# Transformer blocks on eight cores: core C's stacks copied inside SBUF, a residual kept shifted, a shorter Newton step, and new turns

## The chip, the cores and the metric

The kernel runs on the 8 cores of one Trainium2 chip. Each core computes 4 of the 32 sequences with the same program; no data pass between cores. The metric is the device time in microseconds (us) of the slowest core. Per core there are five engines: TensorE (PE: matmuls and transposes), VectorE (DVE), ScalarE (ACT), GpSimd (POOL) and SyncE (SP), which here only issues transfers (DMAs). Each engine works through its own queue in order, and the queues meet at semaphores.

## The reference, cut to what matters

x is 32 x 256 tokens x 128 features. Two layers, each an attention and a feed-forward part between adaptive norms:

```
h = layernorm(x)*(1+ca)+sa ;  x = x + ga * A(h)         # A: 8 heads of 64, causal, q and k + sinusoids
h = layernorm(x)*(1+cb)+sb ;  x = x + gb * B(h)         # B: two layers, below
h = layernorm(x)*(1+ca')+sa';  x = x + ga' * C(h)       # C: 16 heads of 8, rotary, full attention
h = layernorm(x)*(1+cb')+sb';  x = x + gb' * D(h)       # D: gated, fp4 quantized, 128 -> 352 -> 128
B, each of its 2 layers, on its own residual y:
  s = shift_token(y)          # features 0..63 as they are, features 64..127 of the token before
  q, k = l2norm(s @ wq)*qs, l2norm(s @ wk)*ks, rotary with decay ; v = s @ wv
  y = y + local_attention(q, k, v, window 64) @ wo
  s = shift_token(y) ; a, g = layernorm(s) @ w1 + b1 ; y = y + (a * gelu(g)) @ w2 + b2
```

## The kernel before, in words

**Lanes and turns.** A core's four sequences are lanes a, b, c, d. Each lane runs the same list of steps: `x_in`, a norm (`tok`, `stats`, `rstd`, `normed`, `feat`, `norm_out`), core A in head pairs, `out`, a norm, B's layer 0 (`shift`, `qk`, `v`, `rnorm`, `rot`, `turn`, `pads`, core B0, `out`, `shift`, norm, `gate`, `up`, `down`), layer 1, then `x_of_B`, `C.rows`, a norm, `C.qk`, `C.v`, `C.split`, `C.stack`, core C, and D. A fifth list s quantizes D's weights, prepares the rotary tables and, on SP, loads the late weights. `TURNS` writes out for each engine in which order it takes the steps of the five lists ("b a2" is one step of b, two of a). Nothing reorders them at run time: an engine that waits in one lane's step waits for all lanes.

**The residual of B.** `yT` (128 features x 256 tokens) holds y. `shift` (DVE, lines 1345 to 1353, four times in a lane) copies its two halves of 64 rows into `shifted`, the second one column further on; `qk`, `v` and the second norm's transposes on PE read `shifted`. `out` and `down` add into `yT`; `x_of_B` adds the gated y to `xT`. `yT` is first written by ACT in `norm_out` 1, and later holds C's residual under the name `xT_c`.

**The Newton step.** `rnorm` makes 1/|q| and 1/|k| of the 32 sums of squares per token: logarithm and exponential on ACT, then a Newton step of five small DVE operations (lines 1392 to 1399), q's part with the sign turned. `rot` on POOL multiplies the keys; q's factors go into the exponential's scale. Scores leave PSUM through one DVE operation (line 1235) that adds a mask and keeps the negated maximum.

**Core C.** 16 heads of 8 features. q and k are each split into three bf16 parts (`C.split`: q on POOL, k on DVE; five dependent steps each) whose nine products make up the rows 0 to 71 of the `stacks`: bf16, [128 rows, q or k, 16 heads, 256 tokens], in the region `front`. Three more rows carry minus the maximum (in q: `neg_rows`) and ones (in k); rows 75 to 127 are zero. SP builds them: `C.rows` (line 631) loads rows 72 to 127 from DRAM, 896 KB per lane, once the lane's last `down` has been taken; `C.stack` 0 to 5 (line 640) write each part three times into a DRAM buffer `bounce`, 192 KB each, as soon as its split is done; once the six have landed, four reads (line 649, 288 KB each) bring the rows back, two for each group of 8 heads. On PE, `max` (line 770) multiplies q and k over all 128 rows for the maxima that DVE takes (line 1201), and the first one of each group waits for its group's loads; `rows` (line 780) turns the maxima into rows that SP copies into the stack (line 661, `neg_rows`), and `weights` (line 790) multiplies again for the exponentials, its first waiting for that copy. `late_weights` loads C's weights `w_c` (384 KB) and `c_rope` (512 KB) into `early`, on SP's queue behind the first lane's `C.rows`.

Of the kernel before, what the change touches and what calls it, by code (L numbers as in the profile page):

```python
# [18 lines left out]
ALU = mybir.AluOpType  # L19
# [6 lines left out]
P = 128  # L26
# [32 lines left out]
SS_SCALE = 2.0 ** 17  # L59

# [106 lines left out]
def rotary_phases(l):  # L167

    return ([("shift", 2 * l)] + [("qk", l, u) for u in range(4)] + [("v", f"B{l}", t) for t in range(NT)]
            + [("rnorm", l)] + [("rot", l, u) for u in (2, 3)] + [("turn", l, u) for u in range(4)]  # L170
            + [("pads", l)])


def geglu_phases(l):

    return [("shift", 2 * l + 1)] + norm_phases(2 + l) + [("gate", l), ("up", l), ("down", l)]


BEFORE_A = [("x_in",)] + norm_phases(0) + [("A.qk", n) for n in range(4)] + [("v", "A", t) for t in range(NT)]
# [3 lines left out]
            + [("C.qk",), ("C.v",), ("C.split",)] + [("C.stack", n) for n in range(len(C_PARTS) + CGROUPS)])  # L183
# [13 lines left out]
def lane_steps(L):  # L197
# [5 lines left out]
    return (first + BEFORE_A[:1] + mod[0] + BEFORE_A[1:] + mod[1] + core("A") + BEFORE_B0 + core("B0") + BEFORE_B1  # L203
# [7 lines left out]
def in_turns(turns, steps):  # L211

    at = [0] * len(steps)
    for n, runs in enumerate(turns.split()):
# [18 lines left out]
    ),  # L233
    "gpsimd": (
# [1363 lines left out]
```

## Time and profile before

| What | us |
|---|---|
| median of 3 runs (lowest, highest) | 449.79 (448.14, 449.97) |
| the profiled execution's own time | 447.06 |
| its span, slowest core (all eight) | 445.3 (434.7 to 445.3) |
| TensorE busy | 373.5 (84%) |
| VectorE busy | 343.1 (77%) |
| ScalarE busy | 291.4 (65%) |
| GpSimd busy | 165.0 (37%) |
| bytes moved by DMA | 22.71 MB |

The span is that of one profiled execution on its slowest core, from first to last instruction; the execution's time is a little longer. An engine's busy time leaves out waits, semaphores and the issuing of DMAs. Matmuls are pipelined, so a busy TensorE need not be at its peak. Times in the views are microseconds from the start of the span, and L770 is line 770 of the kernel.

### The profile page before, as it was taken

How to read it: one execution, taken by the hardware profiler on the slowest of the kernel's cores; microseconds unless marked ns; L12 is line 12 of the kernel's file. 1: busy time of each engine (PE TensorE's matmuls, PEld its weight loads, DVE VectorE, ACT ScalarE, POOL GpSimd, SP SyncE). 2: the span in 40 equal slices, each digit the busy share in tenths (PEclk: the TensorE clock that was granted, in tenths of full speed). 3: DMA queues.
4: the chain of work that ended last, by engine and by line, in shares of the span. 5: the costliest groups of instructions: out<-in, count | busy, mean ns of one | idle time of the engine just before them, and what ended most of it. 6: DMA issues, size and time to landing. Idle time of an engine off the chain costs nothing.

```text
span 445.3 us, 7885 instructions; the slowest of 8 cores (434.7 to 445.3 us)
## 1 busy us (share of the span) xinstructions
PE 373.5 (84%) x2433; PEld 242.4 (54%) x2433; DVE 343.1 (77%) x1163; ACT 291.3 (65%) x785; POOL 165.0 (37%) x220
## 2 busy tenths in 40 slices
PE   2889899979996998998988989388886799988556
PEld 1654656646653666665554666267564455545334
DVE  4697563996799766899989657357999899786994
ACT  1117898679887799957798989635242378885213
POOL 5002364686466832656528363436014100011000
PEclk9999999999999999999999999979998899999588
DMA  6970000000000000000000001935665720000001
GB/s 157 273 250 1 2 1 1 1 1 1 0 2 1 1 1 1 0 3 0 1 1 2 1 2 42 197 111 161 189 144 161 198 73 3 1 3 2 0 0 47
DMA packets 21756, 22.71 MB, mean 51 GB/s; under 512 B 2058, under 2 KB 19188, under 8 KB 21492
## 3 DMA queue, kind: packets, MB, share of 16 engines
q1 hardware_dynamic: 21716, 22.22, 18.6%
q8 instruction: 20, 0.33, 0.3%
q14 instruction: 20, 0.16, 0.1%
HBM read 16.87 MB, written 5.24 MB: 50 GB/s over the span
## 4 chain that ended last, share of the span: by engine, by line
PE 42%; DVE 27%; ACT 15%; DMA 7%; issue 4%; POOL 3%; SPq 2%; DVEq 0%
PE banks L881 7%; ACT back L1090 6%; PE banks L888 5%; PE banks L875 4%; PE banks L858 4%; PE banks L826 4%; DVE back L1235 4%; DMA early<-in_c_rope 3%; PE banks L807 3%; ACT front L1102 3%; PE banks L973 3%; PE banks L790 3%; DVE neg_c L1201 3%; POOL back L749 2%; ACT back L1102 2%
## 5 line engine op out<-in xcount | busy, mean ns | idle before, releaser
L749 POOL TENSOR_TENSOR back<-back,rz 128x256 f32<-128x256 f32 x96 | 71.3, 766 | 94.9 <-DVE rz L1249 94.9
L1102 ACT ACTIVATE front<-banks 128x512 f32<-128x512 f32 (+3 forms) x116 | 71.4, 643 | 47.5 <-PE banks L881 27.1
L1102 ACT ACTIVATE back<-banks 128x512 f32<-128x512 f32 (+1 forms) x120 | 56.9, 495 | 36.0 <-PE banks L790 20.1
L1235 DVE CUSTOM_DVE_ANT_0 back<-banks,masks 128x128 f32<-128x128 f32 x192 | 52.7, 331 | 20.8 <-PE banks L826 20.4
L1090 ACT ACTIVATE back<-back,bias,qk_rn 128x128 f32<-128x128 f32 (+1 forms) x128 | 64.8, 510 | 4.0 <-DVE bias L1243 3.9
L703 POOL TENSOR_TENSOR rstd<-rstd,minus_half 128x2 f32<-128x2 f32 x24 | 17.6, 731 | 100.6 <-DVE rstd L1307 100.5
L881 PE MATMUL banks<-wqkv_b,shifted 128*128 128x512 f32 x96 | 50.4, 619 | 4.2 <-DVEq L1380 2.4
L709 POOL TENSOR_TENSOR back<-back 128x512 f32<-128x512 f32 x32 | 40.5, 1276 | 17.8 <-DVE back L1376 17.8
L826 PE MATMUL banks<-front 64*128 64x128 f32 (+2 forms) x384 | 40.6, 334 | 6.1 <-ACT back L1102 5.2
L1201 DVE TENSOR_REDUCE neg_c<-banks 128x2 f32<-128x512 f32 x64 | 41.3, 684 | 5.5 <-PE banks L770 5.2
L858 PE MATMUL banks<-front 128*64 128x128 f32 (+2 forms) x384 | 37.4, 320 | 3.4 <-ACT front L1102 3.2
L826 PEld LDWEIGHTS banks<-front 64*128 64x128 f32 x384 | 26.2, 189 | 21.3 <-issue 18.1
L888 PE MATMUL banks<-hT,early 128*128 128x256 f32 x96 | 27.5, 437 | 10.0 <-DMA early<-in_c_rope 7.5
L858 PEld LDWEIGHTS banks<-front 128*64 128x64 f32 x384 | 23.3, 136 | 22.4 <-ACT front L1102 13.5
L844 PE MATMUL banks<-ident,back 128*128 128x128 f32 x96 | 27.5, 286 | 6.1 <-POOL back L749 4.0
L1090 ACT ACTIVATE back<-back,negmax 128x128 f32<-128x128 f32 x64 | 28.3, 452 | 3.0 <-DVE negmax L1235 3.0
L888 PEld LDWEIGHTS banks<-hT,early 128*128 128x128 f32 x96 | 20.0, 219 | 15.6 <-DMA early<-in_c_rope 7.9
L790 PE MATMUL banks<-front 128*128 128x256 bf16 x128 | 24.0, 284 | 4.0 <-DMA front<-neg_rows 1.9
L770 PE MATMUL banks<-front 128*128 128x256 bf16 x128 | 22.7, 286 | 4.9 <-DVE neg_c L1201 4.0
L846 PE MATMUL banks<-ident,back 128*128 128x128 f32 x96 | 26.2, 273 | 0.0
L845 PE MATMUL banks<-ident,back 128*128 128x128 f32 x96 | 26.2, 273 | 0.0
L1137 ACT ACTIVATE front<-banks 128x512 f32<-128x512 f32 x32 | 18.8, 593 | 10.6 <-PE banks L881 10.5
(157 smaller groups left out, 785.7 us busy)
## 6 DMA issues: line engine op xcount, KB each, us to landing
bounce<-back SPq DMA_DIRECT2D x24, 192.0 KB, 2.6
front<-bounce SPq DMA_DIRECT2D x16, 288.0 KB
front<-in_c_rows SPq DMA_DIRECT2D x4, 896.0 KB
wqkv_b<-in_wqkv_b SPq DMA_DIRECT2D x2, 768.0 KB
early<-in_wqkv_a SPq DMA_DIRECT2D x3, 256.0 KB, 6.5
w<-in_w SPq DMA_DIRECT2D x2, 341.0 KB
normed<-in_x SPq DMA_DIRECT2D x4, 128.0 KB, 3.9
xpos<-in_c_xpos SPq DMA_DIRECT2D x2, 256.0 KB, 6.2
```

Source lines behind the costliest of these rows:

```text
L709: g.tensor_tensor(qk_cos[L][:, u, :], qk_cos[L][:, u, :], qk_sin[L][:, u % 2, :], ALU.add).then_inc(rotary_sum[L], 1)
L749: last = g.tensor_tensor(weights, weights, rz[L][:, two, t:t + 1].broadcast_to([P, 2, cols.stop - cols.start]), ALU.mult)
L790: last = mm(ps(L, name)[:, s * T:(s + 1) * T], k[:, h, s * P:(s + 1) * P], q[:, h, :], start=True, stop=True)
L826: last = mm(ps(L, f"S{p}.{a}")[:, cols_of(core, t)], qT[L][rows, c, t * P:(t + 1) * P], kT[L][rows, c, first_key(core, t):(t + 1) * P], st ...
L844: tp(turned[:, 0:P], weights[:, 0:P], ident[:])
L858: last = mm(acc[DH * a:DH * (a + 1), s * P:(reach, T)[s]], v_ab[L][:, s, 2 * c + a, :], probsT[L][:, a, s * reach:(reach, reach + P)[s]], ...
L881: mm(ps(L, name)[:, 0:w.shape[-1]], src[:, t * P:(t + 1) * P], w, start=True, stop=True).then_inc(sem_filled(L, name), 1)
L888: last = mm(ps(L, name)[0:w.shape[-1], col:col + T], w, src, start=True, stop=True)
L1090: last = f(weights, weights, ACT.Exp, scale=scale, bias=shift[:, b, t:t + 1], accum_out=z[L][:, b, t:t + 1])
L1102: f(dst, src, func).then_inc(sem_taken(L, name), 1)
L1201: v.tensor_reduce(neg_c[L][:, C_ORDER[n], :], ps(L, name).rearrange("p (t n) -> p t n", t=NT), AX_X, ALU.max, negate=True).then_inc(sem_ta ...
L1235: last = v.tensor_tensor_reduce(pair_probs[L][:, b, mine], ps(L, name)[:, cols_of(core, t)], masks[:, 0 if core == "A" else 1, mine], -1.0 ...
```

## The change

**Stacks.** `bounce` is gone. Each `C.stack` step issues three copies from the part (128 partitions x 256 bf16) straight into 8 rows of the stack (8 x 16 heads x 256), 64 KB each: 18 per lane, all counted on one semaphore. `C.rows` loads only the three rows of ones, 24 KB; nothing writes rows 75 to 127, and the matmuls read rows 0 to 71 (max) or 0 to 74 (weights). The first `max` waits for all 19 transfers; the group of heads 8 to 15 has no wait of its own.

**The shifted form.** `yT` is no longer written by B. `norm_out` 1 (ACT), `out`, `down` and `x_of_B` (DVE) work on `shifted` in two halves each (`HALVES`), and the four `shift` steps of a lane are gone.

**Newton.** Three operations instead of five; all factors come out negative, so the masks of core B and the scale in line 1235 change sign with them.

**Turns.** `stats` 0 and its `rstd` come ahead of `x_in`, and all five orders in `TURNS` are new. On SP the first lane is now c, still followed by `late_weights`; the lanes then leave as c, a, b, d where they left as b, a, d, c.

```diff
+HALVES = [(slice(0, P // 2), slice(0, T)), (slice(P // 2, P), slice(1, T + 1))]
-BEFORE_A = [("x_in",)] + norm_phases(0) + [("A.qk", n) for n in range(4)] + ...
+BEFORE_A = norm_phases(0)[:3] + [("x_in",)] + norm_phases(0)[3:] + [("A.qk", n) for n in range(4)] + ...
...
-    STACK_DMAS = [3, 2]
+    STACK_DMAS = 1 + 3 * len(C_PARTS)
...
-                sp.dma_start(front[L][C_DATA:P, :], a["c_rows"]).then_inc(stack_loaded[0][L], 16)
+                sp.dma_start(front[L][C_DATA:CSTACK, CHEADS * T // 2:], a["c_ones"]).then_inc(stack_loaded[L], 16)
...
-                    rows = bounce[L][w, m] if w == 0 else bounce[L][w, :, m]
-                    sp.dma_start(rows.rearrange("r p n -> p r n"), parts[L][:, w, m, :].unsqueeze(1).broadcast_to(
-                        [P, 3, T])).then_inc(parts_bounced[L], 16)
-                    return
-                if n == len(C_PARTS):
-                    sp.wait_ge(parts_bounced[L], 16 * len(C_PARTS))
-                g = n - len(C_PARTS)
-                heads = slice(CGROUP * g, CGROUP * (g + 1))
-                for w in range(2):
-                    sp.dma_start(stacks[L][0:C_DATA, w, heads, :], bounce[L][w].rearrange(
-                        "a b (d h) n -> (a b d) h n", h=CHEADS)[:, heads, :]).then_inc(stack_loaded[g][L], 16)
+                for r in range(3):
+                    at = (3 * m + r, 3 * r + m)[w] * CDH
+                    sp.dma_start(stacks[L][at:at + CDH, w], parts[L][:, w, m, :]).then_inc(stack_loaded[L], 16)
...
-                if n % CGROUP == 0:
-                    g = n // CGROUP
-                    pe.wait_ge(stack_loaded[g][L], 16 * STACK_DMAS[g])
+                if n == 0:
+                    pe.wait_ge(stack_loaded[L], 16 * STACK_DMAS)
...
-                    v.tensor_tensor(yT[L][:], ps(L, name)[:, 0:T], yT[L][:], ALU.add).then_inc(y_ready[L], 1)
+                    for rows, cols in HALVES:
+                        last = v.tensor_tensor(shifted[L][rows, cols], ps(L, name)[rows, 0:T], shifted[L][rows, cols],
+                                               ALU.add)
+                    last.then_inc(y_ready[L], 1)
...
-            elif phase == "shift":
-                v.tensor_copy(shifted[L][0:P // 2, 0:T], yT[L][0:P // 2, :])
-                v.tensor_copy(shifted[L][P // 2:P, 1:T + 1], yT[L][P // 2:P, :]).then_inc(shift_done[L], 1)
...
                 v.tensor_tensor(ss, ss, y, ALU.mult).then_inc(rnorm_step[L], 1)
                 dve.wait_ge(rnorm_step[L], n + 4)
-                v.tensor_tensor(ss, ss, y, ALU.mult).then_inc(rnorm_step[L], 1)
+                v.scalar_tensor_tensor(ss, ss, 0.5, y, ALU.mult, ALU.mult).then_inc(rnorm_step[L], 1)
                 dve.wait_ge(rnorm_step[L], n + 5)
-                v.tensor_scalar(ss, ss, -0.5, 1.5, ALU.mult, ALU.add).then_inc(rnorm_step[L], 1)
-                dve.wait_ge(rnorm_step[L], n + 6)
-                v.scalar_tensor_tensor(y[:, 0:2], y[:, 0:2], -1.0, ss[:, 0:2], ALU.mult, ALU.mult)
-                v.tensor_tensor(y[:, 2:4], y[:, 2:4], ss[:, 2:4], ALU.mult).then_inc(rnorm_step[L], 1)
+                v.scalar_tensor_tensor(y, ss, -1.5, y, ALU.add, ALU.mult).then_inc(rnorm_step[L], 1)
```

## Rows read from the trace of the kernel before

**Rows 1.** The page: busy time and share by engine; the chain that ended last.
```profile
PE 373.5 (84%) x2433; PEld 242.4 (54%) x2433; DVE 343.1 (77%) x1163; ACT 291.3 (65%) x785; POOL 165.0 (37%) x220
...
PE 42%; DVE 27%; ACT 15%; DMA 7%; issue 4%; POOL 3%; SPq 2%; DVEq 0%
```

**Rows 2.** Spans and mean granted TensorE clock of the cores.
```profile
core 3: 434.7 us, clock 0.976
```

**Rows 3.** Core 0 by stretches: length; busy PE, PEld, DVE, ACT, POOL; clock, DMA share, GB/s.
```profile
25.00:275.00 250.00, 226.57 (x1463) 146.88 (x1463) 195.50 (x776) 203.86 (x584) 129.43 (x153) 0.99 0.03 9
275.00:290.00 15.00, 7.03 (x44) 5.04 (x44) 6.61 (x33) 10.88 (x32) 5.62 (x8) 0.92 0.88 180
290.00:345.00 55.00, 45.40 (x270) 32.98 (x274) 45.92 (x120) 20.31 (x47) 18.34 (x27) 0.93 0.57 154
...
405.00:445.30 40.30, 25.23 (x96) 16.04 (x94) 30.93 (x74) 11.49 (x36) 1.38 (x2) 0.78 0.05 14
```

**Rows 4.** The chain that ended last in order of time: start, us, what.
```profile
275.36 15.41 DMA early<-in_c_rope
290.81 3.76 PE banks L888 x8
...
305.36 1.94 PE banks L888 x8
...
323.92 4.30 DMA front<-neg_rows
```

**Rows 5.** SP's queue, 262 to 360 us: start, us of issuing, line, transfer.
```profile
274.41 0.34 SPq L631 DMA_DIRECT2D front<-in_c_rows  x1
...
296.17 3.39 SPq L640 DMA_DIRECT2D bounce<-back  x6
302.93 2.41 SPq L649 DMA_DIRECT2D front<-bounce  x4
```

**Rows 6.** DMA issues of core 0 with KB each and us to landing.
```profile
front<-in_c_rows SPq DMA_DIRECT2D x4, 896.0 KB
...
early<-in_c_rope SPq DMA_DIRECT2D x1, 512.0 KB, 15.4
out_x<-normed SPq DMA_DIRECT2D x4, 128.0 KB, 1.8
...
ident<-in_c_ident SPq DMA_DIRECT2D x1, 64.0 KB, 2.4
```

**Rows 7.** The same list for core 3.
```profile
early<-in_c_rope SPq DMA_DIRECT2D x1, 512.0 KB, 9.7
```

**Rows 8.** PE in order of time around the first C.qk; idle time in brackets.
```profile
290.81 3.76 PE L888 MATMUL banks<-hT,early 128*128 128x256 f32 x8 [7.50 <-DMA early<-in_c_rope]
```

**Rows 9.** Lines 640, 661 (issue ns, min/median/max) and 770 (idle before it).
```profile
L640 SPq DMA_DIRECT2D bounce<-back x24: 359/450/901, 296.2 to 348.1; - x24
...
L661 SPq DMA_DIRECT2D front<-neg_rows x8: 698/714/874, 323.9 to 389.5; - x8
...
  DMA front<-bounce: 2.1, 2
```

**Rows 10.** Groups by line on DVE: busy us, mean ns, idle before.
```profile
L1353 DVE COPY shifted<-yT 64x256 f32<-64x256 f32 x16 | 10.5, 657 | 0.2
...
L1352 DVE COPY shifted<-yT 64x256 f32<-64x256 f32 x16 | 7.3, 459 | 0.4
...
L1416 DVE SCALAR_TENSOR_TENSOR yT<-banks,columns,yT 128x256 f32<-128x256 f32 x8 | 3.8, 475 | 0.2
...
L1343 DVE TENSOR_TENSOR yT<-banks,yT 128x256 f32<-128x256 f32 x8 | 3.4, 422 | 3.7 <-PE banks L973 3.5
...
L1396 DVE TENSOR_SCALAR qk_ss<-qk_ss 128x32 f32<-128x32 f32 x8 | 2.2, 278 | 0.3
...
L1398 DVE SCALAR_TENSOR_TENSOR qk_rn<-qk_rn,qk_ss 128x16 f32<-128x16 f32 x8 | 1.4, 175 | 0.3
```

**Rows 11.** DMA queue in the stretch 295.9 to 302 us.
```profile
q1 hardware_dynamic: 2379, 1.17, 64.4%
```

More of the change, by code:

```diff
@@ L167, in rotary_phases @@
 def rotary_phases(l):
-    return ([("shift", 2 * l)] + [("qk", l, u) for u in range(4)] + [("v", f"B{l}", t) for t in range(NT)]
+    return ([("qk", l, u) for u in range(4)] + [("v", f"B{l}", t) for t in range(NT)]
             + [("rnorm", l)] + [("rot", l, u) for u in (2, 3)] + [("turn", l, u) for u in range(4)]
@@ L174, in geglu_phases @@
 def geglu_phases(l):
-    return [("shift", 2 * l + 1)] + norm_phases(2 + l) + [("gate", l), ("up", l), ("down", l)]
-BEFORE_A = [("x_in",)] + norm_phases(0) + [("A.qk", n) for n in range(4)] + [("v", "A", t) for t in range(NT)]
+    return norm_phases(2 + l) + [("gate", l), ("up", l), ("down", l)]
+BEFORE_A = norm_phases(0)[:3] + [("x_in",)] + norm_phases(0)[3:] + [("A.qk", n) for n in range(4)] + [("v", "A", t) for t in range(NT)]
 BEFORE_B0 = out_phases("A") + norm_phases(1) + rotary_phases(0)
@@ L182 @@
 BEFORE_C = (out_phases("B1") + geglu_phases(1) + [("x_of_B",), ("C.rows",)] + norm_phases(4)
-            + [("C.qk",), ("C.v",), ("C.split",)] + [("C.stack", n) for n in range(len(C_PARTS) + CGROUPS)])
+            + [("C.qk",), ("C.v",), ("C.split",)] + [("C.stack", n) for n in range(len(C_PARTS))])
 AFTER_C = [("C.tok",), ("C.norm",), ("C.out",)] + norm_phases(5) + [("D.h",)] + [("D.quant", 0, k) for k in range(4)]
@@ L394, in build @@
     rz_c = per_lane("rz_c", [P, 2 * NT, CGROUP])
-    bounce = [nc.dram_tensor(f"bounce_{L}", (2, 3, 3, CDH * CHEADS, T), BF16, kind="Internal").ap() for L in range(LANES)]
     ff_s = per_lane("ff_s", [P, 2, NT * FF // BLOCK])
@@ L441, in build @@
     k_split_step = lane_sem("k_split_step")
-    parts_bounced = lane_sem("parts_bounced")
-    stack_loaded = [lane_sem(f"stack_loaded{g}") for g in range(CGROUPS)]
+    stack_loaded = lane_sem("stack_loaded")
     neg_split_step = lane_sem("neg_split_step")
@@ L789, in core_step @@
                 for s in range(NT):
[L790 removed]
+                    last = mm(ps(L, name)[:, s * T:(s + 1) * T], k[0:CSTACK, h, s * P:(s + 1) * P], q[0:CSTACK, h, :],
                               start=True, stop=True)
@@ L1122, in phase_step @@
                 act.wait_ge(*is_filled(L, f"feat{k}"))
+                if k == 1:
+                    for rows, cols in HALVES:
+                        last = f(shifted[L][rows, cols], ps(L, "feat1")[rows, 0:T], ACT.Identity, bias=bias[rows],
+                                 scale=gain[rows])
+                    last.then_inc(sem_taken(L, "feat1"), 1)
+                    return
                 f(dst[:], ps(L, f"feat{k}")[:, 0:T], ACT.Identity, bias=bias, scale=gain).then_inc(
@@ L1415, in phase_step @@
                 dve.wait_ge(*is_filled(L, f"B{l}.y"))
-                v.scalar_tensor_tensor(yT[L][:], ps(L, f"B{l}.y")[:, 0:T], b2[:, l:l + 1], yT[L][:],
-                                       ALU.add, ALU.add).then_inc(y_ready[L], 1)
+                for rows, cols in HALVES:
+                    last = v.scalar_tensor_tensor(shifted[L][rows, cols], ps(L, f"B{l}.y")[rows, 0:T],
+                                                  b2[rows, l:l + 1], shifted[L][rows, cols], ALU.add, ALU.add)
+                last.then_inc(y_ready[L], 1)
                 v.engine_nop().then_inc(sem_taken(L, f"B{l}.y"), 1)
@@ L1422, in phase_step @@
                 dve.wait_ge(y_ready[L], 4)
-                v.scalar_tensor_tensor(xT[L][:], yT[L][:], mod_col(L, 5), xT[L][:], ALU.mult,
-                                       ALU.add).then_inc(x_ready[L], 1)
+                for rows, cols in HALVES:
+                    last = v.scalar_tensor_tensor(xT[L][rows], shifted[L][rows, cols], mod_col(L, 5)[rows],
+                                                  xT[L][rows], ALU.mult, ALU.add)
+                last.then_inc(x_ready[L], 1)
             elif phase == "C.qk":
```

43 lines of the change are left out of this document (19 added, 24 removed), and 120 rows, old and new, of the table TURNS.

## The prediction

> **What bounds the kernel now.** I read the page first. It gives TensorE (PE) 84% and VectorE (DVE) 77% of the span [rows 1], so neither bounds the whole, and the question is where PE stands idle. The table of cores comes next [rows 2]: they run the same program, yet core 3 ends 10.6 us before core 0 (445.3 - 434.7). Something that the program does not fix costs that much. The table by stretches says where [rows 3]. From 25 to 275 us PE is busy 226.57 of 250, so it is idle 23.4, spread thin. From 275 to 290 it is busy only 7.03 of 15, while the DMA engines are busy 88% of it. In 290 to 345 PE idles 9.6 more, and in the last 40.3 us 15.1 at a granted clock of 0.78, where DVE is busy 30.93: a tail of dependent steps.
>
> The chain of waits names the hole [rows 4]. From 275.36 to 290.81 everything hangs on c_rope, 15.41 us from issue. Then the eight matmuls of C.qk take 3.76 us, where another lane's eight take 1.94: after the idle stretch the granted clock was under 1.0 (0.93 in the mean from 290 to 345 [rows 3]), so part of this was at the lower of its two levels (1.2 and 2.4 GHz). The chain also has two landings of neg_rows, of which the first took 4.30 us. The queue of SP shows why [rows 5]: the C.rows transfer of lane b was issued at 274.41, just ahead of c_rope. It is 896 KB, as large as both late weights together (384 and 512 KB). Core 3 got its c_rope in 9.7 us instead of 15.4 [rows 6, 7]: this is the spread of the cores.
>
> **The change part by part.** I make the sum on core 0 against its span of 445.3; the profiled execution took 447.06, the median of the runs shown is 449.79.
>
> *Late weights.* They still go out behind the first lane's C.rows, which waits for that lane's B1.y. But C.rows is now 24 KB. At the 180 GB/s of the stretch 275 to 290 [rows 3] the 920 KB take 942/180 = 5.2 us. Take 2.4 us, the landing of the 64 KB ident [rows 6], for the fixed part: landed 7.6 us after the first issue, as if at 274.4 + 7.6 = 282.0. PE came to C.qk at 290.81 - 7.50 = 283.3, where the profile has its idle time begin [rows 8]. So the data would be there 1.3 us early. The new order puts 14 PE steps between the first lane's last down and its C.qk where there were 15, much the same cover. Gone: 7.50 of idle time and 3.76 - 1.94 = 1.8 of slow matmuls, together **-9.3**. Bounds: -5.7 (only what core 3's landing gains, 15.4 - 9.7) and -10.6 (the whole spread of the cores).
>
> *Fewer bytes in the C stage.* Out go 4 x 896 KB of rows, 24 x 192 KB into DRAM and 16 x 288 KB back; in come 72 x 64 KB. The two slow neg_rows landings had such transfers ahead of them on the same engines. The output, issued when nothing else moves, lands in 1.8 us [rows 6]. So the two landings may each lose 2.5; I count half, since other work then becomes last: **-2.5**, bounds 0 and -5.
>
> *How soon a stack is there.* Before, a lane's six bounces and four reloads take from the first issue to the last issue's end (302.93 + 2.41) - 296.17 = 9.2 us [rows 5], and the data come some 2 us later: about 11 for all heads, 10 for the first group. Now there are 18 issues in a row and one landing, and the first max waits for all heads. What one issue costs no row shows for this form. Nearest by source, length of run and partitions is the bounce, median 450 ns; nearest as an SBUF to SBUF fold is neg_rows, 714 ns [rows 9]. 18 of them give 8.1 or 12.9 us, plus a landing of 1.8: 9.9 or 14.7. I take 500 ns, nearer to the bounce, because source tile and 512-byte runs are the same: 10.8, no later than now, **0**. The high bound counts, because the new order gives the stack less cover: 14, 22, 13 and 33 PE steps between C.qk and first max of lanes a, b, c, d, where it was 19, 19, 32 and 18. PE waited for a stack only 2.1 us in all before [rows 9], so there is little to win: bounds -2 and, if 14.7 holds, 3 us in each of three lanes, +9.
>
> *The shifted form.* DVE loses the copies L1352 and L1353, 7.3 + 10.5 = 17.8 us [rows 10]. It gains halves. Time goes by columns, so a half of 64 rows costs a whole: one more for each L1343 (3.4), L1416 (3.8) and x_of_B (4 x 0.48 = 1.9): 9.1 back. The copies also differ among themselves, 459 and 657 ns in the mean for the same size; the operations that read PSUM lie at 422 and 475. ScalarE gets one more half per lane, 4 x about 0.5, in a stage where it is not last.
> The Trainium skill, in "SBUF — State Buffer", says that a DVE operation using both SBUF port pairs and a GpSimd operation lock each other out. The slow copies agree with it; with them gone GpSimd, too, would be held up less. The sum does without it.
>
> *The Newton step.* L1396 (2.2 us) and the pair L1398 and L1399 (each 1.4 by the row of the first) become one operation of 32 columns, about 8 x 0.2: -3.4. A wait goes out of the chain too. DVE in all: -17.8 + 9.1 - 3.4 = **-12.1** of 343. That is not on one path. DVE is 27% of the chain that ended last [rows 1], so I count 27%, **-3**; bounds 0 (PE hides it) and -8 (DVE paces the C stage and the tail, over half its time).
>
> *Statistics first and the new turns.* The statistics need only the loaded x, so they may pass the wait for the transpose; but q and k still wait for weights and the fp4 weights' steps on DVE, and the copy to xT stands in the same queue a few steps on: 0 to -1. The orders redistribute the same work. The lanes now leave as c, a, b, d instead of b, a, d, c; the last lane's second quantization starts 22 steps from DVE's end where it was 23. That end is as long as before; but the two last lanes are farther apart, their first quantizations 72 and 46 steps from the end against 65 and 57. I count **-1** for all of it, bounds +5 and -7: what the 23.4 us of thin idle time and the tail could give or lose by a fifth.
>
> Also moved: the max matmuls read 72 rows instead of 128, with the same columns, and the mask's sign moves; both at nothing, since the number of matmuls and their columns stay. SP's own load grows from 24 x 0.45 + 16 x 0.36 to 72 x 0.5, 17 to 36 us; it has about 100 us for it. But it is one queue: the 18 issues of lane b stand ahead of lane c's second rows, and four parts of lane d (12 issues, 6 us) ahead of lane a's first rows. Each rows transfer gates a lane's weights on PE; the order leaves 5 to 10 PE steps there, as now.
>
> Sum: -9.3 - 2.5 - 3 - 1 = **-15.8**; I round down to 15 for what moves elsewhere, as the two halves of the idle time are not independent. 445.3 - 15 = 430.3 of span, and 449.8 - 15 = **435**.
>
> **The rivals.**
> *SP's queue is the bound in C (slower).* If an issue costs 0.87 us, the longest seen for neg_rows [rows 9], a stack is there after 18 x 0.87 + 1.8 = 17.5 us, 6 to 7 later than now, in four lanes: +26, and -15 turns to +11, **461**. It decides from where four lanes' delays eat 15 us, 3.8 each: an issue of about 0.72 (18 x 0.72 + 1.8 = 14.8, against 11 now). For it: fold, SBUF on both sides, 18 serial issues and a wait for all of them. Against it: the median and not the longest is what repeats.
> *Half of it.* If only three lanes lose 3 us each, the +9 above leave 449.8 - 15.8 + 9 = **443**.
> *The copies themselves pace it.* Eight destination partitions may spread over few DMA engines. In the stretch of the first bounces the engines moved 1.17 MB at a 64.4% share of 16 in 6.1 us, 18.6 GB/s each [rows 11]. On 16 engines 64 KB take 0.22 us, on 8 0.44, below the issue; only packets twice as slow (0.88) would show, with the same 443 or worse.
> The Trainium skill, in "DMA: Bandwidth & Descriptors", section on why a DMA increments its semaphore by 16, has the count of engines divide the slowest dimension of both patterns: 8 here. By it the copies still hide behind 0.5 us issues.
> *The order was the limit.* If the new turns also take a third of the thin idle time of 25 to 275, 8 us more go: **427**.
> *The transfer is hidden anyway or merely moved.* If c_rope still stalls the first lane, since HBM serves eight cores at once, -9.3 shrinks to -5.7: **439**.
>
> **How the numbers follow.** Forecast (stall gone, stacks in time, 431 to 440) 0.58; order the limit 0.14; half (441 to 447) 0.15; no change within 0.5%, which is 447.5 to 452 and about what a measurement of this kernel can tell from none, 0.06; slower 0.07. The range of 8 in 10 leaves out the slower case and the ends of the others: **427 to 446**. Faster 0.87, same 0.06, slower 0.07.
>
> **What would show it.** PE busy over 12 of 15 us ahead of the first C.qk, its eight matmuls at 1.9 us; all cores within some 4 us; DVE busy near 331; SP issues of the new copies near 0.5 us and a first max without a long DMA wait; neg_rows landings near 2 us. I am wrong if those issues take 0.7 us or more and PE waits for the stack in each lane, if c_rope is still in the chain, or if the thin idle time between 25 and 275 has grown.

## Result: 471 us, slower, and the profile after

The changed kernel took 471.44 us (median of 4, 462.58 to 480.24), the kernel before beside it 448.97 (446.87 to 449.97). The ratio is 1.0325, with a 95% interval of 1.025 to 1.040: slower. The prediction was 435 us, range 427 to 446. In some executions of a program on eight cores one die runs at a lower clock whatever the kernel; I therefore read core 0 of the changed kernel (span 456.0, clock 0.944), which was not touched by that, and beside the ratios, which leave such executions out, I give for each kernel a *die span*: in each execution the median span of the four cores of the die that was done sooner, and of these the median over all executions.

The same stretches of core 0 as [rows 3], same columns:

```profile
25.00:275.00 250.00, 229.19 (x1500) 151.98 (x1501) 184.34 (x771) 208.26 (x603) 131.14 (x157) 0.99 0.04 13
275.00:290.00 15.00, 11.30 (x83) 8.34 (x81) 10.35 (x30) 11.84 (x31) 8.06 (x12) 1.00 0.42 60
290.00:345.00 55.00, 38.06 (x202) 26.68 (x202) 40.52 (x101) 13.53 (x27) 11.52 (x17) 0.84 0.25 40
345.00:405.00 60.00, 48.89 (x398) 25.50 (x398) 42.82 (x101) 34.60 (x68) 4.27 (x7) 0.86 0.24 32
```

The hole of [rows 3] is gone: from 275 to 290 TensorE (PE) is busy 11.30 us instead of 7.03. Up to 275 it is busy 2.6 us more (229.19 against 226.57). What was won there is lost in the next row. From 290 to 345 PE is busy 38.06 where it was 45.40, so 7.3 us of work are left over, at a granted clock of 0.84 where it was 0.93.

The chain that ended last, in order of time (start, us, what), in the part that answers to [rows 4]:

```profile
289.38 6.00 DMA front<-back
...
318.80 3.01 DMA front<-back
...
348.29 6.39 DMA front<-back
```

The landing of c_rope has left the chain. In its place stands, in three lanes, the landing of the last copy into the stack: 15.4 us together. SP's queue, as in [rows 5], and the line of the copies (issue ns, min/median/max):

```profile
263.72 0.40 SPq L631 DMA_DIRECT2D early<-in_w_c  x1
264.15 0.55 SPq L631 DMA_DIRECT2D early<-in_c_rope  x1
277.72 12.27 SPq L645 DMA_DIRECT2D front<-back  x18
```
```profile
L645 SPq DMA_DIRECT2D front<-back x72: 609/614/778, 277.7 to 365.0; - x72
```

One issue takes 0.614 us, and 18 of them with what lies between 12.27. Both late weights are out by 264.7, and the list of DMA issues has c_rope landing in 5.9 us on this core (15.4 in [rows 6]). What PE waits for, at the first product on the stack and over all lanes (line, busy us, mean ns, idle before it by releaser):

```profile
295.42 1.04 PE L763 MATMUL banks<-front 72*128 72x256 bf16 x4 [7.18 <-DMA front<-back]
```
```profile
L763 PE MATMUL banks<-front 72*128 72x256 bf16 x128 | 26.6, 312 | 22.6 <-DMA front<-back 19.5 <-DVE neg_c L1203 3.0
```

From the first issue to the first product it is 295.42 - 277.72 = 17.7 us, and the wait for the stack, counted as in [rows 9] over TensorE's matmuls (19.5) and its weight loads (20.1), is 39.6 us where it was 2.1. Both counts see the same wait, so what PE loses by it is about 20 us. The last issue begins at 289.38 (the 18 are over at 277.72 + 12.27 = 289.99), and its data have landed 6.0 us after that, not the 1.8 that one small transfer needs. The stretch of the first stack's copies, by 40 slices (busy tenths of the 16 engines) and as a sum (packets, MB, share):

```profile
DMA  0004234265666666665666566666666565660000
...
q1 hardware_dynamic: 2454, 1.20, 48.2%
```

Some six tenths of the sixteen engines' time is taken, evenly, and this goes on for about 4 us after the last issue. Data flow in 33 of the 40 slices, 15.1 us, so 1.20 MB go at 79 GB/s, and the 64 KB of one copy take 0.83 us where its issue takes 0.68: the data fall behind the issues, copy by copy. For the time that an engine is busy it is 1.20 MB in 18.3 x 0.482 x 16 = 141 us, 8.5 GB/s, where the bounces moved 18.6 [rows 11].

VectorE (DVE) of core 0 is busy 332.8 us, against 343.1 [rows 1]. The lines that answer to [rows 10] (line, shapes, busy us, mean ns, idle before):

```profile
L1412 DVE SCALAR_TENSOR_TENSOR shifted<-banks,columns,shifted 64x256 f32<-64x256 f32 x16 | 7.7, 482 | 4.7 <-PE banks L986 4.6
L1347 DVE TENSOR_TENSOR shifted<-banks,shifted 64x256 f32<-64x256 f32 x16 | 6.7, 421 | 5.9 <-PE banks L969 5.8
...
L1421 DVE SCALAR_TENSOR_TENSOR xT<-shifted,mod_t,xT 64x256 f32<-64x256 f32 x8 | 4.1, 516 | 0.3
...
L1392 DVE SCALAR_TENSOR_TENSOR qk_ss<-qk_ss,qk_rn 128x32 f32<-128x32 f32 x8 | 2.5, 317 | 0.3
L1394 DVE SCALAR_TENSOR_TENSOR qk_rn<-qk_ss,qk_rn 128x32 f32<-128x32 f32 x8 | 2.1, 262 | 0.3
...
L1390 DVE TENSOR_TENSOR qk_ss<-qk_ss,qk_rn 128x32 f32<-128x32 f32 x8 | 1.5, 188 | 2.2 <-ACT qk_rn L1148 2.1
```

The halves cost what was forecast, 9.4 us more for 9.1. The Newton step saved more than forecast, as its first two operations were slow in the kernel before:

```profile
L1394 DVE TENSOR_TENSOR qk_ss<-qk_ss,qk_rn 128x32 f32<-128x32 f32 x8 | 4.5, 566 | 0.3
L1392 DVE TENSOR_TENSOR qk_ss<-qk_ss,qk_rn 128x32 f32<-128x32 f32 x8 | 3.9, 490 | 4.6 <-ACT qk_rn L1146 4.6
```

By its lines the step went from 3.9 + 4.5 + 2.2 + 1.4 + 1.3 = 13.3 to 1.5 + 2.5 + 2.1 = 6.1 us. DVE's busy time fell by 10.3 us all the same, not by 12.1: some other lines grew, and the lines of DVE add up to more than its busy time (397.7 against 343.1 us before), so the difference can't be split by lines.

### The profile page after: what moved, and what is told of

It is laid out like the page before. It is cut to its first block, busy times and chain, and to the rows that moved or that the text cites. A ratio compares the mean times of both kernels' runs of the same rounds, so it can differ in the third digit from the quotient of the medians.

```text
span 478.5 us, 7883 instructions; the slowest of 8 cores (456.0 to 478.5 us)
## 1 busy us (share of the span) xinstructions
PE 406.4 (85%) x2433; PEld 263.0 (55%) x2433; DVE 333.3 (70%) x1135; ACT 292.5 (61%) x787; POOL 163.2 (34%) x220
## 3 DMA queue, kind: packets, MB, share of 16 engines
q1 hardware_dynamic: 20308, 13.93, 13.3%
## 4 chain that ended last, share of the span: by engine, by line
PE 57%; DVE 20%; SPq 6%; issue 5%; ACT 5%; DMA 4%; POOL 3%; POOLq 0%; DVEq 0%
PE banks L874 10%; PE banks L881 6%; PE banks L851 6%; PE banks L819 6%; PE banks L868 6%; SPq L645 6%; PE banks L969 4%; DVE neg_c L1203 3%; PE banks L800 3%; DMA front<-back 3%; PE banks L783 3%; PE banks L837 2%; PE banks L763 2%; PE banks L986 2%; DVE back L1237 2%
## 5 line engine op out<-in xcount | busy, mean ns | idle before, releaser
L1086 ACT ACTIVATE back<-back,bias,qk_rn 128x128 f32<-128x128 f32 (+1 forms) x128 | 64.8, 512 | 0.3 <-DVE bias L1246 0.2
L874 PE MATMUL banks<-wqkv_b,shifted 128*128 128x512 f32 x96 | 57.6, 700 | 1.5 <-DVEq L1415 0.7
L819 PE MATMUL banks<-front 64*128 64x128 f32 (+2 forms) x384 | 43.1, 349 | 5.1 <-DVE negmax L1237 2.9
L763 PE MATMUL banks<-front 72*128 72x256 bf16 x128 | 28.4, 328 | 21.4 <-DMA front<-back 18.4
L851 PE MATMUL banks<-front 128*64 128x128 f32 (+2 forms) x384 | 40.7, 343 | 1.9 <-ACT front L1098 1.6
L851 PEld LDWEIGHTS banks<-front 128*64 128x64 f32 x384 | 25.1, 146 | 26.1 <-ACT front L1098 11.6
L819 PEld LDWEIGHTS banks<-front 64*128 64x128 f32 x384 | 27.9, 201 | 20.1 <-issue 15.6
L837 PE MATMUL banks<-ident,back 128*128 128x128 f32 x96 | 29.0, 302 | 4.1 <-POOL back L744 4.1
L783 PE MATMUL banks<-front 75*128 75x256 bf16 x128 | 27.8, 307 | 2.6 <-ACT back L1098 1.4
L881 PE MATMUL banks<-hT,w 128*128 128x256 f32 (+1 forms) x96 | 28.9, 447 | 1.2 <-ACT hT L1125 0.7
L763 PEld LDWEIGHTS banks<-front 72*128 72x128 bf16 x128 | 12.5, 112 | 30.1 <-DMA front<-back 18.9
L838 PE MATMUL banks<-ident,back 128*128 128x128 f32 x96 | 27.9, 291 | 0.0
L839 PE MATMUL banks<-ident,back 128*128 128x128 f32 x96 | 27.8, 290 | 0.0
```

Source lines behind the costliest of these rows:

```text
L763: last = mm(ps(L, name)[:, t * T:(t + 1) * T], q[0:C_DATA, h, t * P:(t + 1) * P], k[0:C_DATA, h, :], start=True, stop=True)
L783: last = mm(ps(L, name)[:, s * T:(s + 1) * T], k[0:CSTACK, h, s * P:(s + 1) * P], q[0:CSTACK, h, :], start=True, stop=True)
L819: last = mm(ps(L, f"S{p}.{a}")[:, cols_of(core, t)], qT[L][rows, c, t * P:(t + 1) * P], kT[L][rows, c, first_key(core, t):(t + 1) * P], st ...
L851: last = mm(acc[DH * a:DH * (a + 1), s * P:(reach, T)[s]], v_ab[L][:, s, 2 * c + a, :], probsT[L][:, a, s * reach:(reach, reach + P)[s]], ...
L874: mm(ps(L, name)[:, 0:w.shape[-1]], src[:, t * P:(t + 1) * P], w, start=True, stop=True).then_inc(sem_filled(L, name), 1)
L881: last = mm(ps(L, name)[0:w.shape[-1], col:col + T], w, src, start=True, stop=True)
```

## The experiments

All runs in one view; the die span of the kernel before lay at 440.7 to 442.1 in the four sessions of experiments. "Stack" is how it gets there, "rows" what the two products of core C work on, "inputs" whether the late ones go ahead of, or no longer behind, an 896 KB transfer.

| run | stack | turns | rows | inputs early | shift, Newton | die span | ratio to before (95%) |
|---|---|---|---|---|---|---|---|
| changed kernel | copies | new | 72/75 | yes | yes | 459.5 | 1.0325 (1.025 to 1.040) |
| e1 | memory | new | 72/75 | yes | yes | 443.4 | none |
| e2 | copies | old | 72/75 | yes | no | 454.7 | 1.0253 (1.0213 to 1.0293) |
| e3 | memory | old | 72/75 | yes | no | 438.6 | 0.9955 (0.990 to 1.001) |
| e4 | memory | old | 128 | yes | no | 437.3 | 0.9891 (0.9799 to 0.9984) |
| e5 | memory | old | 128 | no | yes | 437.2 | 0.9894 (0.9839 to 0.995) |
| e6 | memory | old | 72/75 | yes | yes | 439.2 | 0.9939 (0.9907 to 0.9971) |
| e10 | memory | old | 128 | yes | yes | 435.6 | 0.9818 (0.979 to 0.9847) |
| e14 | memory | old | 72/75 | yes | yes | 439.5 | 0.9928 (0.989 to 0.9966) |
| e12 | memory | new | 128 | yes | yes | 444.4 | 1.0038 (1.0001 to 1.0075) |
| e13 | copies | new | 128 | yes | yes | 459.6 | none |
| e8 | copies, two queues | new | 72/75 | yes | yes | 456.6 | 1.0242 (1.0169 to 1.0315) |
| e9 | fold once, then copy | new | 72/75 | yes | yes | 468.8 | 1.0608 (1.0552 to 1.0663) |
| e7 | 12 copies | new | 48/51 | yes | yes | 464.9 | 1.0601 (1.0522 to 1.068) |
| e15 | 12 copies | new | 128 | yes | yes | 451.4 | none |

**Is it the copies or the order?** Two pairs differ in the stack alone: the changed kernel without its copies (e1), and the kernel before with rows free of zeros, with copies (e2) and without (e3).

```diff
 e1: after, C.stack
-                for r in range(3): sp.dma_start(stacks[L][at:at + CDH, w], parts[L][:, w, m, :])
+                six bounces into memory and four reloads, as before; the wait by group of heads is back
 e3: before
-  sp.dma_start(front[L][C_DATA:P, :], a["c_rows"])
+  sp.dma_start(front[L][C_DATA:CSTACK, CHEADS * T // 2:], a["c_ones"]); products on rows 0:72 and 0:75
 e2: e3, with the copies of after in place of bounces and reloads
```

> The changed kernel with the stacks built through DRAM again (six bounces of 192 KB and four reloads of 288 KB a lane, inside the six steps of the new turns); ones rows of 24 KB, shifted form, Newton and turns stay new. Theory A, the copies are too slow (18 in a row took 17.7 us to the first max in the changed kernel, PE waited 19.5 us for three stacks): the stack is there in about 11 us, the wait falls under 5 us, and the time is 463 - 15 to 20 = 443 to 448. Theory B, the new turns leave too little cover for any stack and are worse elsewhere: PE still waits over 10 us and the time stays over 455.

> The kernel before with the 18 copies a lane and the 24 KB of ones alone; its own turns, shift steps and Newton step stay. Theory A (the copies are too slow whatever the order): -9 for the late weights and +4 to +7 for each of three or four stacks, 452 to 465, slower than before. Theory B (the new turns are to blame): the old order's 18 to 32 PE steps cover the stacks, the late weights' 9 us are won, 440.

> The kernel before with only the rows of zeros gone: 24 KB of ones instead of 896 KB a lane, matmuls over 72 and 75 rows; bounces stay. Theory A (the large transfer ahead of the late weights made the 7.5 us hole): c_rope lands in 5 to 8 us, the hole closes, 449 - 9 = 440, and the cores end within 4 us of each other. Rival (the hole moves to the next wait in the C stage): 446 or more, c_rope off the chain but PE as idle from 290 to 345.

Measured: e1 467.48 us (459.49 to 471.8), e2 459.78 (458.54 to 481.52), e3 444.49 (443.05 to 448.08), before 450.78. e1 has no ratio, so its die span is what is compared. By die spans the copies cost 459.5 - 443.4 = 16.1 us in the new order and 454.7 - 438.6 = 16.1 in the old; for the old order the ratios give less, 1.0253 - 0.9955, which is 13 us. Theory A of e2 holds; e1's die span is 2.7 us over the 440.7 of before, nearer to its theory A than to the 455 or more of theory B. The old order is no cure. Part of the cost is not waiting: over the eight cores of the profiled executions PE is idle 63.2 us in e3 and 74.5 in e2 (medians), 11.3 more, and busy 377.1 and 381.2, 4.1 more for the same 2433 matmuls, at a clock of 0.94 where e3 has 0.96. e3 itself came out between its two theories: the hole of 275 to 290 us is closed (PE busy 13.77 of 15), but from 290 to 345 PE is busy 43.35 us, less than the 45.40 of before, and 444.49 is not the 440 of theory A. SP's queue in e1 and the chain that ended last, at the first stack:

```profile
277.97 3.72 SPq L646 DMA_DIRECT2D bounce<-back  x6
283.62 1.55 SPq L653 DMA_DIRECT2D front<-bounce  x4
```
```profile
283.98 4.92 DMA front<-bounce
```

Issued from 277.97, there at 283.98 + 4.92 = 288.9: 10.9 us by way of memory with 10 issues, against 17.7 by the copies with 18.

**Is it the issue or the data?** e8 gives the nine copies of the queries' parts to GpSimd's own queue. e9 folds each part once and then carries folded rows on in long runs.

```diff
 e8: C.split on GpSimd, after its last operation; SyncE issues those with w == 1
+                for m in range(3):
+                    for r in range(3):
+                        g.dma_start(stacks[L][at:at + CDH, 0], parts[L][:, 0, m, :]).then_inc(q_stacked[L], 16)
 e9: C.stack
-                for r in range(3): one copy each
+                one copy into rows (3 * m, m)[w] * CDH; after all six have landed
+                    stacks[L][24r:24(r + 1), 1] <- stacks[L][0:24, 1] and, by m, 8 rows of stacks[L][.., 0], r = 1, 2
```

> The changed kernel with the 9 copies of the queries' parts issued by GpSimd on its own queue, right behind its split, and the 9 of the keys' parts by SyncE as before. Theory of the issue (0.68 us per copy one after another on one queue is the limit): both queues together need half as long, the stack is there some 10 to 12 us after the first issue, and the kernel is 450 to 458. Theory of the data (the folding packets themselves take twice as long and keep eight of the sixteen engines full): the packets get slower still, the stack is there after 15 to 17 us as before, and the kernel stays at 458 to 475. An issue on GpSimd may cost it more than SyncE's 0.6 us; if it is above 1.2 us, GpSimd's own work is late and the kernel is longer than the changed one whatever the data do.

> The changed kernel with each lane's 18 copies replaced by 6 that fold a part of 128 rows into 8 once (64 KB each), and, once these have landed, 8 that carry folded rows on in runs of 8 KB (2 for the keys' stack of 24 rows each, 6 for the queries' parts). The folding bytes fall to a third. Theory A1 (the fold from 128 rows to 8 is slow whichever way, as its packets take twice as long on half of the engines): the folding takes about a third of its 18 us, the second step 4 to 6 us more, the stack lies ready some 10 to 13 us after the first issue instead of 18, and the time falls by 8 to 15 us from that of the changed kernel: 449 to 458. Theory A2 (what costs is each issue on the queue, 0.6 us and a landing of 2 us each time): 14 issues and two landings, 8.5 + 4 = 12.5 us, much the same. The two part in the trace: in A1 the six folding copies land 4 us or more after their last issue, in A2 about 2.

e8: 462.37 us (458.92 to 466.67). Its copies on core 0, the two queues and the DMA engines of 278 to 297 us:

```profile
279.11 6.24 SPq L648 DMA_DIRECT2D front<-back  x9
```
```profile
281.76 5.49 POOL L739 DMA_DIRECT2D front<-back  x9 [0.65 <-DVE back L1453]
```
```profile
DMA  0000032442585769999689967727555500300000
...
q1 hardware_dynamic: 1230, 0.61, 24.7%
q0 software_dynamic: 432, 0.60, 21.6%
```

The last issue now ends at 287.25 instead of 289.99, and both queues start 1.4 us or more later than in the changed kernel, so the issuing is over after 8 us instead of 12. Yet the engines are busy with these bytes until about 293, where it was 294: 14.1 us from the first issue instead of 16.4, and 6 us beyond the last one. For the time that an engine is busy the two queues move 0.61 MB / (19 x 0.247 x 16) = 8.1 and 0.60 / (19 x 0.216 x 16) = 9.1 GB/s. The first product starts at 295.40, as before, but says nothing here, since PE comes to it straight from other work. So in the main the data set the pace, not the issue; 4 us less of issuing brought 2.3 us. The kernel, 462.37 us, lies in the range of the theory of the data (458 to 475). What was gained, about 3 us of die span, comes with a new wait. PE and what it waits for:

```profile
PE banks L878 <- DVE normed L1327: 13.6, 4, 6.4
PE banks L847 <- POOL back L753: 9.7, 7, 4.6
...
PE banks L773 <- DMA front<-back: 6.5, 3, 3.0
```

The wait for the stack fell from 19.5 to 6.5 us, while those behind GpSimd, held up 5.49 us by its own nine issues, and VectorE rose from 4.9 and 7.0 to 9.7 and 13.6.

e9: 478.52 us (473.03 to 511.92), against my 449 to 458. The six folds of core 0 start at 280.00 and the first carrying copy is issued at 287.72; the copy that lands last is issued at 293.29 and takes 3.68 us, so the stack is there after 17.0 us, hardly sooner. Folding 0.39 MB ran at 0.39 / (7.8 x 0.325 x 16) = 9.6 GB/s for the time that an engine is busy; fewer folding bytes bought time, and the second step with its own landing, 9.3 us, gave it back. Worse, SyncE now waits for a landing in the middle of each stack, with other lanes' transfers behind it. The waits for the stack rose to 24.5 us. Both theories missed: they had the stack ready after 10 to 13 us, and the kernel no longer than the changed one, and neither counted the queue behind the wait.

**VectorE's part, and the inputs.** e5 is the kernel before with the shifted form and the short Newton step alone; e4 issues the late inputs ahead of the whole core C traffic; e10 does both.

```diff
 e4, e10: SyncE, ahead of the turns
+        for lane in range(LANES):
+            sp.wait_ge(*is_filled(lane, "A.out"))
+        for done, dst, src in late_loads():
+            sp.dma_start(dst, src).then_inc(done, 16)
```

> The kernel before with the late weights issued as soon as all four lanes have finished core A's output matmul, ahead of the first C.rows; nothing else. Theory A: the wait for c_rope is gone whole, and the 1.8 us of slow matmuls with it, 449 - 9 = 440, as e3 within 2 us. Rival (the 896 KB transfers cost as much further on, in bounces and neg_rows that stand behind them): e3 is faster than this by 3 us or more.

> The kernel before with the shifted form of the residual and the shorter Newton step alone: full rows through memory, one input transfer, the old turns. Theory A (the copies made the loss; VectorE's saving is a small gain of its own, the prediction's -3 us with bounds 0 and -8): 442 to 450 us beside 449 to 451 of before, likeliest 447, with VectorE's busy time down from about 343 to about 332 us. Theory B (the shifted form puts a read of PSUM in a chain that TensorE waits for, so part of the loss is here): 452 to 458.

> The kernel before with the shifted form, the short Newton step, and the transfer of the late inputs issued ahead of the rows' own traffic: full rows with their zeros, bounce through memory, old turns. If the gains are of their own places they add up: late inputs first measured 442.6 beside 450.8 of before (-1.1%), VectorE's saving -3 us: 436 to 442 us, ratio 0.97 to 0.985. If both fill the same holes, it is as long as late inputs first alone, 441 to 445.

e4 442.57 us (441.55 to 445.84) beside 450.78; e5 443.15 (440.7 to 446.65) and e10 439.53 (438.88 to 441.52) beside 448.10. Theory A of e5 holds: VectorE's part is a gain of its own, -4.7 us by the ratio (448.1 x (1 - 0.9894)). The inputs give -4.9 by e4's ratio, about half of the 9 that its theory A had, and e3 is not faster than e4, which its rival wanted. Beside e5 they give 448.1 x (0.9818 - 0.9894) = -3.4. In e10 the two gains add up, as expected, nearly whole: -8.2 where the parts make -9.6. e10 is the fastest of all the kernels run, 1.8% under the one before, and holds neither the copies nor the new turns.

**The order of turns.** e6 leaves out only the copies and the new turns; e12 is e10 in the new order.

```diff
 e6:  after, with bounces and reloads in eight steps and TURNS, rotary_phases, geglu_phases, BEFORE_A of before
 e12: e1 with full rows (c_rows, 128 rows in both products) and late inputs ahead
```

> The changed kernel with the stacks carried through memory instead of copied, and with the order of turns of before; rows without the zeros, the small transfer of late inputs ahead, the shifted form and the short Newton step stay. Theory A (only the copies lose): the sum of the small gains seen so far, 440 to 445 us, under the kernel before, and as long as or a little longer than the same kernel in the new turns on an undisturbed chip. Theory C (the new turns are worth something of their own, as their place for the statistics lets TensorE run without the holes): 446 to 450 here, while the new turns with the bounce lie lower.

> The shifted form, the short Newton step, the late inputs issued ahead and full rows through memory, in the new order of turns: what differs from the kernel with the same edits in the old order (439.5 us beside 448.1 of before, ratio 0.982) is the order of turns alone. Theory C (the new order is worth something of its own): 432 to 437 us. Theory D (it is no better where the stacks come through memory, as its order was made for other arrival times): 439 to 448.

e6 445.48 us (444.99 to 458.71), a little over the 440 to 445 of its theory A, e12 450.21 (447.86 to 485.35), over the 439 to 448 of theory D. The new order is worse, and more than theory D said: against the same edits in the old order the new one costs 444.4 - 435.6 = 8.8 us of die span with full rows (1.0038 against 0.9818) and 443.4 - 439.2 = 4.2 without the zeros (e1, e6). PE's waits on core 0 (us, times, longest), first in the new order (e12), then in the old (e10):

```profile
PE banks L773 <- DMA front<-bounce: 8.4, 4, 3.3
PE banks L878 <- DMA normed<-in_x: 7.6, 1, 7.6
PE banks L878 <- DVE normed L1327: 7.4, 3, 3.2
PE banks L793 <- DMA front<-neg_rows: 5.9, 2, 4.4
```
```profile
PE banks L876 <- DVE normed L1325: 5.6, 6, 2.4
PE banks L876 <- DMA normed<-in_x: 5.4, 1, 5.4
PE banks L771 <- DMA front<-bounce: 4.9, 4, 2.7
...
PE banks L791 <- DMA front<-neg_rows: 1.8, 2, 1.6
```

These four are 29.3 us in the new order and 17.7 in the old, 11.6 apart. Other waits are shorter in the new order: over the eight cores PE is idle 69.9 us in e12 and 64.8 in e10 (medians), 5.1 apart, and busy 374.4 and 370.9, 3.5 apart. One of the four in e12, from SP's queue and the chain that ended last:

```profile
313.68 0.32 SPq L633 DMA_DIRECT2D front<-in_c_rows  x1
316.01 0.86 SPq L661 DMA_DIRECT2D front<-neg_rows  x1
```
```profile
316.01 9.10 DMA front<-neg_rows
```

The new order puts a lane's C.rows just ahead of the first lane's rows, and behind 896 KB those 12 KB land after 9.10 us. With 24 KB ahead of them (e1, cores 4 to 7) PE waits 1.0 to 1.6 us in all for such rows, where e12 has 5.9. This is one reason why the order costs twice as much with full rows. The smaller of the two losses, 4.2 us, can be split: on cores 4 to 7 of e1 (clock 0.935 to 0.950) PE is idle 65.2 us and busy 378.2, over the eight cores of e6 62.7 and 375.6. The 2.5 us more of idle time are about what the wait for the first input (normed<-in_x) grew by, 6.9 to 7.5 us on those cores of e1 against 3.6 to 5.8 in e6. The 2.6 more of busy time, for the same 2433 matmuls, are a lower granted clock. What lowers it there is not shown. With the order goes one more thing: in e1 and e12 the four reloads stand inside the sixth step of C.stack, so SP waits there for the bounces.

**Fewer rows, lower clock.** e7 was to show the price of one copy. It showed something else, and e13 to e15 followed.

```diff
 e7:  after, C_DATA = 6 * CDH; 6 copies of the queries' parts and 6 of the keys' per lane (STACK_DMAS = 1 + 12)
 e13: after, with c_rows loaded and both products on rows 0:128
 e14: e10, products of core C only
-        q[:, h, t * P:(t + 1) * P], k[:, h, :]
+        q[0:C_DATA, h, t * P:(t + 1) * P], k[0:C_DATA, h, :]
-        k[:, h, s * P:(s + 1) * P], q[:, h, :]
+        k[0:CSTACK, h, s * P:(s + 1) * P], q[0:CSTACK, h, :]
 e15: e7, with e13's edit
```

> The changed kernel with 12 copies to a lane instead of 18: the copies of one part of the queries and one repeat of each of the keys' are left out, and the core works with stacks of 48 rows of data (so the products of those parts are left out of the scores; the number and the columns of the matmuls stay). If the copies pace the stack, by issue or by data, a third of them is a third of their time: the stack is there about 12 us after the first issue instead of 17.7, and the kernel is 6 to 15 us shorter than the changed one, 448 to 460. If the loss lies elsewhere, in the new turns or in VectorE's part, it stays within 3 us of the changed kernel's.

> The changed kernel, with its copies, its new turns and its shorter VectorE part, but with the zero rows back: they are loaded with the ones and both core products work on all 128 rows. Same instructions and columns. Theory R (the products on 72 rows run at a lower granted clock than those on 128, and that is part of the loss): the granted clock of core C's stretch rises and the kernel is 5 to 12 us shorter than the changed one, 452 to 462. Theory W (all the loss is the wait for the copies and the order of turns, the clock falls only because TensorE waits): 464 to 473, no shorter than the changed kernel.

> The kernel with the shifted form, the short Newton step and the late inputs first, in the old turns with full rows through memory (439.5 us beside 448.1), with one edit: the two products of core C work on the 72 and 75 rows that hold data, and the zeros are loaded but not used. Nothing else moves. Theory R: the granted clock of the stretch 345 to 405 falls from 1.00 to below 0.95 and the kernel is 3 to 8 us longer, 442 to 448. Theory W: it stays at 438 to 441.

> The kernel with 12 copies to a lane (one part of the queries and one repeat of each of the keys' left out, so their products are missing) with all 128 rows in both products, zeros in those that hold no data. With 48 and 51 rows it took 477 us although its waits for copies had fallen from 19.5 to 7.3 us. Theory R: with the clock held up the shorter waits show, 447 to 456 us. Theory W: it stays above 465.

e7 took 477.06 us (473.95 to 489.4), against my 448 to 460, and longer than the changed kernel with its 18 copies, although a third of them is gone. The stack came as foreseen: the first product starts 291.74 - 278.45 = 13.3 us after the first issue, and PE's wait for copies fell to 7.3 us. But look at 350 to 395 us on core 0 (columns as in [rows 3]), first e7, then e12:

```profile
350.00:395.00 45.00, 44.13 (x248) 20.78 (x241) 25.15 (x57) 18.42 (x36) 0.70 (x1) 0.52 0.06 11
```
```profile
350.00:395.00 45.00, 40.23 (x354) 21.49 (x353) 35.42 (x89) 29.96 (x58) 1.39 (x2) 0.96 0.14 38
```

PE is busy 44.13 of 45 us and yet starts 248 matmuls where the other does 354, because its granted clock is 0.52, which is nearly all of the time the lower of its levels, 1.2 of 2.4 GHz. It does not wait; it is slow. All eight cores show it: from 345 to 405 us their clocks are 0.50 to 0.63. e12 differs from e7 in the way of the stack too; e1, which is nearest to e12 but for the rows (72 and 75), has 0.77 on core 0 in this stretch. e15, the same copies with products on 128 rows, took 463.12 us (447.42 to 474.56); its shortest execution had all cores at a clock of 0.953 to 0.965 and a die span of 443.9, against 473.95 us for the shortest of e7. The median lies between the two theories of e15, this one execution in the range of theory R. e14 is the cleanest: one edit to e10, 445.35 us (442.3 to 458.55), ratio 0.9928 against 0.9818, die span 3.9 us longer. Its stretches of 290 to 345 and 345 to 405 us, and then e10's:

```profile
290.00:345.00 55.00, 42.87 (x246) 28.02 (x249) 49.02 (x116) 19.10 (x44) 15.86 (x23) 0.91 0.65 173
345.00:405.00 60.00, 56.11 (x496) 31.49 (x495) 47.81 (x128) 42.79 (x85) 3.40 (x4) 0.97 0.08 22
```
```profile
290.00:345.00 55.00, 39.97 (x245) 26.84 (x245) 48.55 (x114) 18.62 (x42) 15.36 (x23) 0.97 0.68 174
345.00:405.00 60.00, 54.83 (x496) 30.75 (x495) 48.58 (x129) 43.03 (x86) 3.40 (x4) 1.00 0.08 22
```

From 345 to 405 us all eight cores of e10 have a clock of 1.00, those of e14 0.87 to 0.98. Over the whole, e14's PE is busy 375.2 us and idle 62.4 (medians of the cores), e10's 370.9 and 64.8: slower work, partly made up by shorter waits. The time forecast by theory R (442 to 448) holds, its clock (below 0.95) on some cores only. Where the clock is full, a product costs the same with 72 rows as with 128, a median of 273 ns in both kernels. The Trainium skill, in "TensorE: Matmul & The Clock Gate", section on LDWEIGHTS, has the time of a weight load go by its columns and not by the contraction rows; the trace agrees, with a median of 98 ns for 72 rows and for 128. Yet the kernel got longer, as fewer rows left less of the full clock. e13 shows the limit of it: 480.87 us (478.27 to 489.89), die span 459.6 against 459.5 of the changed kernel. So Theory R fails there: where PE waits 20.8 us for copies, zero rows do not help. But e13, and e15 too, also load 896 KB per lane again, so in e13 a gain by the clock and a loss by the transfers may have cancelled; the runs don't part them.

## Why the prediction was wrong

**What failed is the step "how soon a stack is there".** I set it at 0, bounds -2 and +9. It was 16.1 us in both orders. Three parts of it went wrong. I took 500 ns for an issue, by its likeness to the bounce; neg_rows, the other neighbour, was the better one, and it is 614 ns, 0.68 us with what lies between. I took 1.8 us for the landing, as of one small transfer alone; it was 6.0, since ahead of the last copy there was a backlog. And I had the case of packets twice as slow, 0.88 us a copy, among the rivals, but gave it "the same 443 or worse" and no weight in the sum, though at 18 x 0.88 = 15.8 us it was as large as the longest issues, 18 x 0.87 = 15.7; measured it is 0.83. By the trace a busy engine that folds moves 8.5 GB/s where one that bounces moved 18.6, twice as slow, as that rival had it. The Trainium skill's rule in "DMA: Bandwidth & Descriptors", section on why a DMA increments its semaphore by 16, gave 8 engines. The trace does not settle that: the share is 0.482 over the whole stretch, but 0.62 in its steady part from 282 to 289 us, more than 8 of 16 engines can fill one packet after another. With 8 engines at the bounces' 18.6 GB/s the copies would have been hidden; it is the rate that broke the forecast. The rival "SP's queue is the bound" came closest: a stack after 17.5 us and 461 us; measured 17.7 us and, by the ratio, 448.97 x 1.0325 = 463.6. That its size was right is luck, as it had 0.87 us for an issue and 1.8 for the landing, measured 0.68 and 6.0. Its cause was not right: with two queues (e8) 4 us less of issuing brought the end of the data only 2.3 us nearer to the first issue.

**Late weights, -9.3.** The mechanism held: c_rope lands in 5.9 us, the hole is closed (11.30 us busy). The size did not: -3.4 to -4.9 us in e10 and e4, less than the -5.7 that I had as the smallest gain. I also misread the cover: before, the first lane is b, with 10 PE steps between its last down and its C.qk, and 15 is lane a's; with 14 it grew. And I counted the idle time of one core as if it were the kernel's; part of it is given back in later waits, as e4 shows: its waits for reloads, counted as in [rows 9], are 4.3 + 5.6 = 9.9 us where before had 2.1.

**Fewer bytes, -2.5, and the products on 72 rows, nothing.** Together they have the other sign. The max and weights products on 72 and 75 rows cost +3.9 us (e14), and e6 against e5, fewer bytes, early inputs and short products in one, is +2.0. The fewer bytes by themselves gave nothing that can be measured: e6 and e14 differ in them, and in where the late inputs stand, and have die spans of 439.2 and 439.5 and ratios of 0.9939 and 0.9928. As to the products, I excluded this when I wrote that columns stay the same, and looked only at instruction times, not at the clock.

**Shifted form and Newton, -3.** Right in sign and mechanism, -4.7 measured (e5), within the bounds of 0 and -8, with DVE busy 10.3 us less in the changed kernel and 8.4 in e5 (334.7) for 12.1.

**Turns, -1.** +4.2 us (e1, e6), and +8.8 with full rows; the upper bound was +5. I compared distances in steps, not what lands between them nor what clock PE gets.

From kernel to kernel, in die spans: 441.8 before, 437.2 with the shifted form (-4.6), 439.2 with the light rows and early inputs (+2.0), 443.4 in the new order (+4.2), 459.5 with the copies (+16.1). Not settled are what lowers the clock in the new order, what makes a fold this slow, and why the chip grants less clock to the same products on fewer rows. For the fold it is not the size of the packets, which are as large as the bounces' (1.20 MB in 2454 and 1.17 MB in 2379 [rows 11]); the other difference that the rows show is where they go, 8 partitions of SBUF instead of DRAM, and no run changes that alone.

## What to carry to other kernels

Removing bytes is no gain by itself: a trip through memory in large transfers took 10.9 us where 18 direct copies folding 128 partitions into 8 took 17.7, with half the bytes. Price a chain of small transfers by two rates, what one issue takes and what its data take, let the slower one set the sum, and add the landing behind the backlog. And when an edit takes work away from TensorE, compare its granted clock as well as its waits: a third fewer copies with narrower products made the kernel longer.

## What the runs showed of the hardware that I had not expected

The fold of 128 partitions by 256 bf16 into 8 partitions ran at 8.5 GB/s for the time that an engine was busy, against 18.6 for packets of the same size into DRAM; spread over two queues it stayed at 8.1 and 9.1. With its two products on 72 and 75 rows a kernel had a granted clock of 0.87 to 0.98 on its eight cores in a stretch where it had 1.00 on all of them with 128 rows, and on 48 and 51 rows the clock was 0.52 with PE busy 98% of the time; a product's median was 273 ns with 72 and with 128 rows where the clock was full. And 12 KB issued 2.3 us behind 896 KB landed after 9.1 us.
